# The join of two half maxima in an attention kernel, from VectorE to GpSimd

## The diff under test

VectorE's maxima of the halves are written negated, and its join is gone. GpSimd, ahead of its split, waits for the four maxima of the head and takes the smaller of the two negated halves, in one instruction for each of the two query tiles (one column of 128 partitions, the second operand a scalar for each partition).

```diff
             def split_max(h):
 
+                pool.wait_ge(max_taken, PER_HEAD * (h + 1))
+                for qt in range(QT):
+                    last = pool.tensor_scalar(nmax[:, h % 2, qt:qt + 1], mpart[:, h % 2, qt, 0:1], mpart[:, h % 2, qt, 1:2],
+                                              None, ALU.min)
+                last.then_inc(nmax_ready, 1)
                 pool.wait_ge(nmax_ready, h + 1)
...
                     dve.wait_ge(nmax_ready, h - 1)
-                dve.tensor_reduce(mpart[:, h % 2, r % QT, r // QT:r // QT + 1], max_banks(i), AX_X, ALU.max
-                                  ).then_inc(max_taken, 1)
-
-            def join_max(h):
-                dve.wait_ge(max_taken, PER_HEAD * (h + 1))
-                if h >= 2:
-                    dve.wait_ge(nmax_split, h - 1)
-                dve.tensor_reduce(nmax[:, h % 2, :], mpart[:, h % 2], AX_X, ALU.max, negate=True).then_inc(nmax_ready, 1)
+                dve.tensor_reduce(mpart[:, h % 2, r % QT, r // QT:r // QT + 1], max_banks(i), AX_X, ALU.max,
+                                  negate=True).then_inc(max_taken, 1)
...
-                if r == PER_HEAD - 1:
-                    join_max(h)
```

## The computation

```python
def _L0_attn_a_ref(x, Wq, bq, Wk, bk, Wv, bv, Wp, bp):
    ...
    q = _rope(q)
    k = _rope(k)
    scores = jnp.einsum('bhic,bhjc->bhij', q, k) / np.sqrt(HD)
    attn = jax.nn.softmax(scores, axis=-1)
    out = jnp.einsum('bhij,bhjc->bhic', attn, v)
    ...
x = x + _L0_attn_a_ref(_layernorm(x, axis=-1), ...)
x = x + _L0_ffn_ref(_layernorm(x, axis=-1), ...)
x = x + _L0_attn_b_ref(_layernorm(x, axis=-1), ...)
x = x + _L0_ffn_ref(_layernorm(x, axis=-1), ...)
```

## Where the time went without the edit

| | |
|---|---|
| median of 3 executions (lowest, highest) | 186.15 us (184.49, 186.3) |
| span of the profiled execution, slowest core | 185.2 us |
| spans of the other seven cores | 179.5 to 181.2 us |
| TensorE matmul busy | 161.8 us (87%) |
| VectorE busy | 130.9 us (71%) |
| ScalarE busy | 114.9 us (62%) |
| GpSimd busy | 60.8 us (33%) |
| 60 to 120 us, of 60 us: TensorE, VectorE, ScalarE, GpSimd busy | 58.69, 52.77, 52.95, 25.37 us |
| the 64 maxima of L899: busy, mean | 75.6 us, 1218 ns |
| VectorE idle before L899, of it for the max item of TensorE | 10.1 us, 9.9 us |
| GpSimd idle before L459, all of it for the join | 54.2 us |

### One profiled run, no edit

How to read it: one execution, slowest core, us unless ns; L and a number is a source line. 1 busy time by engine, 2 the same in 40 slices (tenths; PEclk the granted TensorE clock), 3 DMA queues, 4 the chain that set the end, 5 groups by cost and what they waited for, 6 DMA issues and landing times.

```text
span 185.2 us, 3609 instructions; the slowest of 8 cores (179.5 to 185.2 us)
## 1 busy us (share of the span) xinstructions
PE 161.8 (87%) x1333; PEld 74.8 (40%) x1333; DVE 130.9 (71%) x237; ACT 114.9 (62%) x240; POOL 60.8 (33%) x130
## 2 busy tenths in 40 slices
PE   7489859989868999999999999999887897987883
PEld 2146336722332333343433333333333473576542
DVE  1646999712997897989797997997302456999642
ACT  3222447314597898979889898998974754314151
POOL 8737455160444044532556544120110002110000
PEclk9957996558996999999999999999999999999999
DMA  4995003353444446202222012000000000000000
GB/s 132 224 239 199 30 16 85 96 61 50 55 69 68 60 69 210 20 5 21 25 21 21 11 14 25 2 5 0 0 4 0 0 4 0 0 0 0 4 0 28
DMA packets 6804, 8.67 MB, mean 47 GB/s; under 512 B 1934, under 2 KB 4768, under 8 KB 6784
## 3 DMA queue, kind: packets, MB, share of 16 engines
q1 hardware_dynamic: 5220, 7.07, 16.2%
q0 software_dynamic: 1568, 1.38, 6.6%
HBM read 5.37 MB, written 0.33 MB: 31 GB/s over the span
## 4 chain that ended last, share of the span: by engine, by line
PE 56%; DVE 17%; ACT 13%; DMA 7%; issue 5%; SPq 2%; DVEq 0%
PE psum L1335 17%; PE psum L1318 10%; PE psum L1282 9%; DMA probs<-in_trig 7%; ACT probs L651 6%; PE psum L1154 3%; PE psum L1119 3%; ACT L534 2%; DVE kf L792 2%; PE psum L1344 2%; PE psum L1300 2%; DVE probs L785 2%; DVE probs L789 1%; DVE probs L1040 1%; DVE probs L1024 1%
## 5 line engine op out<-in xcount | busy, mean ns | idle before, releaser
L899 DVE TENSOR_REDUCE mpart<-psum 128x1 f32<-128x1024 f32 x64 | 75.6, 1218 | 10.1 <-PE psum L1282 9.9
L651 ACT ACTIVATE probs<-psum 128x512 f32<-128x512 f32 x128 | 69.6, 596 | 8.0 <-PE psum L1318 5.5
L1335 PE MATMUL psum<-probs,v 128*32 128x256 f32 x512 | 40.9, 397 | 0.0
L1318 PE MATMUL psum<-qmx,kst 50*128 50x256 bf16 x256 | 25.3, 273 | 3.4 <-ACT probs L651 2.3
L1282 PE MATMUL psum<-kst,qst 50*128 50x512 bf16 x128 | 25.6, 399 | 0.3 <-ACT kst L577 0.2
L360 POOL DMA_DIRECT2D kst<-k_parts x42 | 24.4, 590 | 4.3 <-DVE k_parts L840 4.1
L459 POOL CAST nmax_p<-nmax 128x4 bf16<-128x4 f32 x16 | 3.2, 202 | 54.2 <-DVE nmax L906 54.2
L1282 PEld LDWEIGHTS psum<-kst,qst 50*128 50x128 bf16 x128 | 6.2, 93 | 24.7 <-issue 20.4
L1335 PEld LDWEIGHTS psum<-probs,v 128*32 128x32 f32 x512 | 10.9, 109 | 12.6 <-issue 11.3
L1318 PEld LDWEIGHTS psum<-qmx,kst 50*128 50x128 bf16 x256 | 9.6, 94 | 14.0 <-ACT probs L651 8.8
L1119 PE MATMUL psum<-acc_sb 128*128 128x512 bf16 x29 | 10.6, 524 | 1.2 <-DVE acc_sb L842 1.2
(11 more groups left out here) (202 smaller groups left out, 211.6 us busy)
## 6 DMA issues: line engine op xcount, KB each, us to landing
probs<-in_trig SPq DMA_DIRECT2D x4, 512.0 KB, 12.4
x<-in_x SPq DMA_DIRECT2D x4, 256.0 KB, 6.0
w_late<-in_w_late SPq DMA_DIRECT2D x1, 832.0 KB, 5.5
kst<-k_parts SPq DMA_DIRECT2D x14, 48.0 KB
kst<-k_parts POOLq DMA_DIRECT2D x14, 48.0 KB, 2.6
kst<-k_parts SPq DMA_DIRECT2D x14, 32.0 KB
kst<-k_parts POOLq DMA_DIRECT2D x14, 32.0 KB, 2.7
qst<-q_scratch SPq DMA_DIRECT2D x2, 168.0 KB
```

Of the source, the lines that this page charges most:

```text
L651: act.activation(probs[:, (h // 2) % 2, h % 2, KT_ITEM * g:KT_ITEM * (g + 1), :].rearrange("p t n -> p (t n)"), bank(n % SLOTS), ACT.Exp, ...
L899: dve.tensor_reduce(mpart[:, h % 2, r % QT, r // QT:r // QT + 1], max_banks(i), AX_X, ALU.max).then_inc(max_taken, 1)
L1318: last = pe.matmul(bank((first + half) % SLOTS)[:, k * OWN:(k + 1) * OWN], kst[a:b, h, t * P:(t + 1) * P], qmx[a:b, h % 2, :], start=True, ...
L1335: last = pe.matmul(acc_strips(pair)[STRIP * s:STRIP * (s + 1), :], v32[:, t, 2 * pair + e, :], probs[:, pair % 2, e, t, :], start=(it == 0 ...
```

## Forecast, written ahead of the run

TensorE, nearly always busy in the first attention's head loop, was taken to bound the kernel. 186.15 us plus 0.5 us lost in tight heads less 0.2 us gained on VectorE gave 186.45 us; predicted 186.4 us, range 185.2 to 188.8 us.

## Measured

The kernel now needs 3.5% more time.

The changed kernel takes 191.71 us (191.31 to 194.94, 4 executions) against 185.43 us (184.49 to 186.3, 4 executions) for the kernel before, a ratio of 1.035 with a 95% interval of 1.027 to 1.043. It is slower, and outside the forecast range of 185.2 to 188.8 us. Ratios in this text compare only executions within 1.5% of the fastest of their kernel, in which neither group of four cores was slowed by a lower clock, while medians and ranges in us are over all executions.

A forecast was written before the change was run, and what follows sets the result against it.

The forecast's parts named there:

- The time to spare: Between the end of GpSimd's difference and the fold's weights load on TensorE: 0.22 us in one kind of head, 0.50 us in the other.
- the tight ones: The 8 heads with 0.22 us between difference and fold; they lose at most 0.1 us each, 0.8 us at most, 0.5 likely.
- The lateness: On GpSimd ahead of the fold: 0.22 us out, 0.42 to 0.50 us in, so the fold's input comes 0.2 to 0.3 us later.
- strongest way to slower: A one-column GpSimd operation with its scalar in memory costs 450 ns: input 0.76 us later, 6.4 us lost, 192.3 us in all.
- The roomy heads hide that: Heads with 0.50 us between difference and fold absorb an input that comes 0.2 to 0.3 us later, without loss.
- The saving on VectorE: The join's 0.08 us a head, 1.3 us over 16 heads, mostly lost again in longer waits for TensorE; 0.2 us counted as gained.

## Looking back

### Why the prediction was wrong

The forecast was 186.4 us, no change within 1%; the kernel takes 3 to 4% more (191.71 against 185.43 us, and 189.54 against 184.42 us when timed again).

**Main cause.** The two one-column minima on GpSimd take 279 ns each, and they stand between a head's last maximum on VectorE and its fold on TensorE, the matmuls that put the maximum into the queries. GpSimd's cast starts 0.61 us after they start, where it started 0.22 us after VectorE's join. Counted from the end of the last maximum to the end of the difference, GpSimd's last instruction ahead of the fold, the way is 1.22 us in place of 0.75. The time from the first to the sixteenth fold, on a core whose clock stayed at 2.4 GHz, rose from 82.0 to 85.3 us. With one 0.19 us operation in place of the pair, still on GpSimd, it fell to 82.2 us, and the kernel was level with the one before (ratio 0.997, interval 0.987 to 1.006). Of the 3.3 us, about 2.3 are the longer way itself; about 1.0 is VectorE waiting in the middle of a head for a sum that GpSimd now makes later.

**The time to spare was misread, and this step failed.** The forecast took the gap from the end of the difference to the fold, 0.22 us in every second head (the tight ones), as slack, and so put the loss at no more than 0.1 us in each. A fold that really waits for the difference starts 0.11 us after its end: on core 5 of the changed kernel 11 of 16 folds stand at 0.11 to 0.12 us, and none sooner. (The first fold of three other cores stands at 0.05 us.) So only 0.10 us was free. The input came 0.47 us later, and 0.37 us was lost, 5.09 to 5.46 us between two folds, where the forecast had at most 0.1. The Trainium skill, Perfetto Trace Analysis, section "Per-instruction lifecycle: what the profiler-reported window actually captures", says that waiting for a semaphore and its propagation lie outside the reported window. By that, a gap between an instruction and one that waits for it is never all slack; the 0.11 us in this trace agrees.

**The lateness was too small as well.** The forecast took the pair with its handover as 0.42 to 0.50 us, from a cast of 0.20 us, and the input as 0.2 to 0.3 us later. The pair with its handover is 0.61 us, and 0.07 us comes on top: GpSimd starts 0.10 us after VectorE's last maximum, VectorE's own join started 0.03 us after it. The input is 0.47 us later. A one-column operation whose second operand is a scalar from memory costs 0.28 us here, not 0.20; neither is it the 450 ns of the same kind on 128 columns, which the forecast named as its strongest way to slower. That way came out near the first measured time (192.3 us forecast for it) by luck: per-operation times of 450 ns did not occur, and the wait for the sum and the clock of the slowest core were not in it.

**"The roomy heads hide that" held in part.** The forecast gave the other heads 0.50 us to spare, read from one of them; on core 5 the gaps in them ran from 0.14 to 0.94 us. From the second to the eighth fold the periods that end in a roomy head's fold did not grow: they even fell, the first by 0.42 us, behind a first period of all that had grown by 0.47 us, and the other two by 0.07 and 0.08 us, which is what the join used to take from VectorE. Behind the eighth fold three of them grew, 6.17 to 6.43, 6.05 to 6.35 and 5.79 to 6.33 us. There a second cost acts that the forecast did not have: VectorE's reciprocal waits in its order for a sum that GpSimd makes behind the minima. With VectorE asking for it one maximum later, the changed kernel's time between the first and the sixteenth fold fell by 1.0 us; with the same two minima put off the way in the kernel before, it rose by 0.9 us.

**Why a late fold is never made good.** The forecast priced each tight head by itself, with VectorE's 10.1 us of waiting as a cushion. Those waits are part of a ring: the fold, the next score pieces behind it in TensorE's order, two maxima of 1.2 us, the join, the split, the next fold. On core 5 the period from the fifth fold to the sixth, into a tight head, adds up so ("third maximum" is the start of the next head's third one):

```
                        fold to third   two      to the end of    to the
                        maximum         maxima   the difference   fold      sum
before                  1.77            2.36     0.75             0.21      5.09
changed                 1.77            2.36     1.22             0.11      5.46
```

Only the last two terms changed. VectorE's waits ahead of its maxima on that core rose from 8.5 to 11.8 us, by as much as the folds came later: they are the result of the late fold and no cushion for it. But for the very first pair of heads (0.47 us lost, 0.42 us given back), the period that follows starts from the late fold and gives back no more than the 0.08 us of the join.

**The saving on VectorE** was rightly taken as small: about 0.08 us in the heads that show it, outweighed in all others.

**Slowest core.** When the change was timed again, the medians were 5.1 us apart. Of these, 2.9 to 3.6 us stand between cores of equal mean clock. The traces put them together from 3.3 us between the folds, about 0.3 us ahead of the first one (at best 12.2 us from VectorE's first maximum to that fold, 11.9 before) and 0.15 us less behind the last. The rest goes with the clock on the slowest core (a mean of 0.93 with the change and 0.94 before, as medians), and that acts ahead of the first fold too: in the profiled executions the slowest core took 17.64 us from its first maximum to the first fold with the change and 16.23 us before, with TensorE at 1.2 GHz for 13.7 us at a stretch, begun 3 us ahead of that maximum, in both, then 89.05 us between the folds against 83.36 us. A long stretch at 1.2 GHz in the head loop, with a mean clock of 0.945 or less between first and sixteenth fold, was no more frequent with the first heads changed (7 of 32 cores in four profiles, against 6 of 24 in three), but it cost 3.7 to 4.0 us there, against 2.8 to 3.0 us on five of those six cores and 3.8 us on one. With the single operation in place of the two minima it cost 3.8 us on two cores, so what makes it dearer stays open.

### What to carry to other kernels

Before work moves to another engine because that one is idle, take the whole time from the last input to the consumer's start, with the handovers, and compare it with the smallest gap that a true wait on that semaphore shows in the trace; only what is above that is to spare. Count the handover into the new engine as well. Two small instructions here cost 0.55 us where one of about the same size cost 0.19 us: if a join must move, look for a form in one instruction. Then look at what stands behind it in the new engine's order and who waits for that.

### What the runs showed of the hardware

A GpSimd minimum of 128 x 1 against a scalar in memory takes 279 ns; a subtraction of 128 x 2 takes 191 ns, a cast of 128 x 4 takes 202 ns. VectorE's join of 128 x 4 took 157 ns. The Trainium skill, GPSIMD Engine Reference, section "3.1 Elementwise — side-by-side cycle accounting", speaks of two software dispatch steps on GpSimd against one on VectorE; the number of steps no run here shows, but the durations fit a cost for each instruction that outweighs the elements, since 128 x 1 takes longer than 128 x 4.

TensorE's clock fell on some cores and not on others in the same kernel. The changed kernel, windows of core 1 and then of core 5 (busy us and instructions for each engine, then the granted clock, where 1.00 is 2.4 GHz and 0.50 is 1.2 GHz, then DMA):

```profile
50.00:55.00 5.00, 3.00 (x27) 1.35 (x25) 4.93 (x5) 4.58 (x10) 2.48 (x7) 0.98 0.34 61
55.00:60.00 5.00, 4.61 (x34) 1.23 (x34) 3.27 (x3) 3.59 (x7) 2.58 (x8) 0.50 0.44 68
60.00:65.00 5.00, 5.00 (x39) 1.32 (x37) 2.45 (x2) 2.67 (x6) 0.46 (x1) 0.50 0.41 67
```

```profile
50.00:55.00 5.00, 2.93 (x32) 1.25 (x35) 4.93 (x5) 4.58 (x10) 2.75 (x7) 1.00 0.42 64
55.00:60.00 5.00, 4.97 (x60) 1.73 (x59) 3.98 (x5) 4.68 (x9) 2.75 (x7) 1.00 0.44 71
60.00:65.00 5.00, 4.67 (x57) 1.64 (x55) 4.30 (x4) 4.31 (x10) 2.75 (x7) 1.00 0.41 63
```

Between 50 and 55 us TensorE is busy for 3.00 us on core 1 and 2.93 us on core 5; core 1 then drops to half the clock for about 10 us, which costs it 3.7 us between the first and the sixteenth fold (89.05 against 85.32 us), and core 5 doesn't. The two had run at different clocks before, and the rows don't show what decides. The kernel before shows such a drop on one core, with 84.96 against 82.02 us. The metric is the slowest of eight cores, so it picks such draws out: in six timings of the changed kernel on one chip the slowest core had a mean clock of 0.919 to 0.945, where others reached 0.972. The sum of the periods between folds, taken on cores at full clock, repeats within 0.1 us (0.2 us on one core) and told the kernels apart where single times did not: with the minima added off the way it was 0.9 us longer, while the medians of all executions were 186.96 and 187.10 us.
